# First expert stage of a four-layer transformer kernel: loop over chunks outside, experts inside, the experts' outputs summed in PSUM

### What does this kernel compute?

```python
def _L0_ffn_ref(tokens, gate_w, W1, b1, W2, b2):
    x = tokens.reshape(T, H)                                  # T = 4096, H = 128
    probs = jax.nn.softmax(x @ gate_w.T, axis=-1)
    top2_w, top2_idx = jax.lax.top_k(probs, 2)
    cap = int(CAPACITY_FACTOR * T / E)                        # E = 8
    counts = jnp.bincount(top2_idx.reshape(-1), length=E)
    keep = (counts <= cap).astype(x.dtype)
    comb = jnp.zeros((T, E), dtype=x.dtype).at[jnp.arange(T)[:, None], top2_idx].add(top2_w)
    comb = comb * keep[None, :]
    h = jax.nn.relu(jnp.einsum('th,ehf->tef', x, W1) + b1[None, :, :])
    y = jnp.einsum('teh,ehf->tef', h, W2) + b2[None, :, :]
    out = jnp.einsum('te,tef->tf', comb, y)
    return out.reshape(B, S, H)

x = _layernorm(x + _L0_attn_ref(x, ...), axis=-1)
x = _layernorm(x + _L0_ffn_ref(x, ...), axis=-1)
```

### What was edited?

The loops change places. For each chunk and each of the 8 experts, VectorE adds the first bias to the first product in PSUM and multiplies the sum with the weights' row (no weight is negative, so the weight may go in ahead of the relu). ScalarE takes the relu: the rounded high half for all experts, the unrounded value for six of them. The low half is made by GpSimd for these six and by VectorE for the other two (experts 1 and 5). The second products of all 8 experts of a chunk accumulate in one PSUM bank, which is started by one product of the second biases with the 8 rows of weights. The accumulator in SBUF, its two memsets and the 64 additions on GpSimd are gone. The norm of a chunk runs one and two chunks behind. The weights' rows are stored by chunk, so that one transfer brings the rows of all 8 experts for one chunk; the first chunk comes in four pieces. All experts' first and second matrices are loaded in one transfer and split ahead of the loop.

```diff
-        weight_rows = nc.dram_tensor(f"{name}_weight_rows", [NE, NC, NB, P], F32, kind="Internal").ap()
-        acc = sb("acc", [P, NC * CH])
+        weight_rows = nc.dram_tensor(f"{name}_weight_rows", [NC, E, NB, P], F32, kind="Internal").ap()
+        e_raw = sb("e_raw", [P, E, EW + 2])
+        wt = [sb(f"wt{i}", [P, E, CH]) for i in range(2)]
...
+        BANKS, BEHIND = 4, 4
+        LOW_DVE = (1, 5)
+        LOW_POOL = tuple(e for e in range(E) if e not in LOW_DVE)
...
             def _(sp):
+                def body(c, i, q):
+                    if not isinstance(c, int) or 0 < c < NC - 1:
+                        wait(sp, t_ready, c * E)
+                        sp.dma_start(flat(wt[1 - i], 0, E), spread(c + 1, 0, E)).then_inc(wt_loaded[1 - i], 16)
+                        wait(sp, down_done, (c - 1) * E + 1)
+                        load_rows(c + 1, 1 - i)
+                    if some(c - 2):
+                        norm.sp_save(sp, c - 2)
...
             def _(pool):
+                def body(c, i, q):
+                    for e in range(E):
+                        if e in LOW_POOL:
+                            k = LOW_POOL.index(e)
+                            pool.wait_ge(h_hi_ready, c * E + e + 1)
+                            settle(pool, net)
+                            pool.tensor_tensor(h_lo[e][:], h[k % 2][:], h_hi[e][:].bitcast(F32),
+                                               ALU.subtract).then_inc(lo_pool, 1)
+                    if some(c - 1):
+                        norm.pool_root(pool, c - 1)
...
-                pool.memset(acc[:, 0:NC * CH // 2], 0.0).then_inc(made, 1)
-                pool.memset(acc[:, NC * CH // 2:], 0.0).then_inc(made, 1)
...
-                def gather(q, i, b, k):
-                    c, n = b * CB + k, number(q, i, b, k)
-                    pool.wait_ge(yw_ready, n + 1)
-                    pool.tensor_tensor(acc[:, at(c)], acc[:, at(c)], yw[k % 2][:], ALU.add).then_inc(acc_ready, 1)
...
             def _(pe):
+                def up(c, e):
+                    wait(pe, t_ready, c * E + e + 1 - BANKS)
+                    product3(pe, H[e % BANKS][:], e_hi[:, e, W1:W1 + P], e_lo[:, e, W1:W1 + P],
                              net.x_hi[:, at(c)], net.x_lo[:, at(c)]).then_inc(h_full, 1)
+                def biases(i, c, q):
+                    pe.wait_ge(rows_loaded[i], 16 * q + 16)
+                    wait(pe, norm.y_staged, c - 1)
+                    pe.matmul(Y[i][:], b2[:], rows[i][:], start=True, stop=False)
+                def down(c, i, e):
+                    if e in LOW_POOL:
+                        pe.wait_ge(lo_pool, c * len(LOW_POOL) + LOW_POOL.index(e) + 1)
+                    else:
+                        pe.wait_ge(lo_dve, c * len(LOW_DVE) + LOW_DVE.index(e) + 1)
+                    product3(pe, Y[i][:], e_hi[:, e, W2:W2 + P], e_lo[:, e, W2:W2 + P], h_hi[e][:], h_lo[e][:],
+                             start=False, stop=e == E - 1).then_inc(down_done, 1)
+                def body(c, i, q):
+                    for e in range(E):
+                        up(c, e)
+                        if e < BEHIND:
+                            if some(c - 1):
+                                down(c - 1, 1 - i, e + E - BEHIND)
+                        else:
+                            if e == BEHIND:
+                                biases(i, c, q)
+                            down(c, i, e - BEHIND)
+                        if e == 4 and some(c - 2):
+                            norm.pe_turn_x(pe, c - 2, TX)
+                        if e == 6 and some(c - 1):
+                            norm.pe_turn_y(pe, c - 1, TY)
...
             def _(act):
+                def rounded(c, e):
+                    act.wait_ge(t_ready, c * E + e + 1)
+                    wait(act, down_done, (c - 1) * E + e + 1)
+                    if e in LOW_POOL:
+                        k = LOW_POOL.index(e)
+                        wait(act, lo_pool, c * len(LOW_POOL) + k - 1)
+                        act.activation(h[k % 2][:], t[e % BANKS][:], ACT.Relu)
+                    act.activation(h_hi[e][:], t[e % BANKS][:], ACT.Relu).then_inc(h_hi_ready, 1)
+                def body(c, i, q):
+                    for e in range(E):
+                        rounded(c, e)
+                        if e == 4 and some(c - 1):
+                            y(c - 1, 1 - i)
+                        if e == 4 and some(c - 2):
+                            norm.act_hi(act, c - 2, TX)
...
             def _(dve):
+                def weigh(c, i, q, e):
...
+                    dve.wait_ge(h_full, c * E + e + 1)
+                    wait(dve, h_hi_ready, c * E + e + 1 - BANKS)
...
+                    dve.scalar_tensor_tensor(out=t[e % BANKS][:], in0=H[e % BANKS][:], scalar=e_raw[:, e, B1:B1 + 1],
+                                             in1=wt[i][:, e, :], op0=ALU.add, op1=ALU.mult).then_inc(t_ready, 1)
+                def lower(c, e):
+                    dve.wait_ge(h_hi_ready, c * E + e + 1)
+                    settle(dve, net)
+                    dve.scalar_tensor_tensor(out=h_lo[e][:], in0=t[e % BANKS][:], scalar=0.0,
+                                             in1=h_hi[e][:].bitcast(F32), op0=ALU.max, op1=ALU.subtract).then_inc(lo_dve, 1)
+                def body(c, i, q):
+                    for e in range(E):
+                        weigh(c, i, q, e)
+                        if e - 1 in LOW_DVE:
+                            lower(c, e - 1)
+                        if e == 2 and some(c - 2):
+                            norm.dve_scale(dve, c - 2)
+                        if e == 5 and some(c - 2):
+                            norm.dve_lo(dve, c - 2, TX)
+                        if e == 7 and some(c - 1):
+                            norm.dve_norm(dve, c - 1, TY)
```

More of the change, by code:

```diff
@@ L2166, in experts_ffn @@
         sem = lambda n: ctx.sem(f"{name}_{n}")
-        norm = Norm(nc, ctx, net, name, last=last)
+        norm = Norm(nc, ctx, net, name)
         gate = Weights(nc, ctx, net, name, P)
-        weight_rows = nc.dram_tensor(f"{name}_weight_rows", [NE, NC, NB, P], F32, kind="Internal").ap()
-        acc = sb("acc", [P, NC * CH])
[L2171 to L2179, removed]
+        weight_rows = nc.dram_tensor(f"{name}_weight_rows", [NC, E, NB, P], F32, kind="Internal").ap()
+        e_raw = sb("e_raw", [P, E, EW + 2])
+        e_hi, e_lo = sb("e_hi", [P, E, EW], F32R), sb("e_lo", [P, E, EW], F32R)
+        b2 = sb("b2", [E, P])
+        rows = [sb(f"rows{i}", [E, CH]) for i in range(2)]
+        wt = [sb(f"wt{i}", [P, E, CH]) for i in range(2)]
+        t = [sb(f"t{i}", [P, CH]) for i in range(BANKS)]
+        h = [sb(f"h{i}", [P, CH]) for i in range(2)]
+        h_hi = [sb(f"h_hi{e}", [P, CH], F32R) for e in range(E)]
+        h_lo = [sb(f"h_lo{e}", [P, CH], F32R) for e in range(E)]
         used = [0]
@@ L2202, in experts_ffn @@
         ones = sb("ones", [P, P])
-        comb, comb_kept = sb("comb", [P, E, NT]), sb("comb_kept", [P, E, NT])
+        comb, comb_kept = sb("comb", [P, E, NT]), sb("comb_kept", [P, NC, E, NB])
         comb_t = sb("comb_t", [P, HALVES, P])
-        one_row = sb("one_row", [NT, P])
-        H = [ps(f"H{i}") for i in range(ROUND)]
+        H = [ps(f"H{i}") for i in range(BANKS)]
         TY, TX = ps("TY"), ps("TX")
@@ L2224, in experts_ffn @@
[L2224 to L2254, removed]
+        e_loaded, e_hi_ready, e_ready, b2_loaded = sem("e_loaded"), sem("e_hi_ready"), sem("e_ready"), sem("b2_loaded")
+        wt_first = [sem(f"wt_first{k}") for k in range(E // 2)]
+        wt_loaded, rows_loaded = [sem(f"wt_loaded{i}") for i in range(2)], [sem(f"rows_loaded{i}") for i in range(2)]
+        h_full, t_ready, h_hi_ready = sem("h_full"), sem("t_ready"), sem("h_hi_ready")
@@ L2256, in some, with pairs @@
+        lo_dve, lo_pool, down_done = sem("lo_dve"), sem("lo_pool"), sem("down_done")
+        STEPS, BEFORE_EXP, COUNTED = NC + 13, NC + 1, NC + 11
+        def pairs(eng, body):
+            body(0, 0, 0)
+            body(1, 1, 0)
+            with eng.Fori(1, NC // 2 - 1) as q:
+                body(2 * q, 0, q)
+                body(2 * q + 1, 1, q)
+            body(NC - 2, 0, NC // 2 - 1)
+            body(NC - 1, 1, NC // 2 - 1)
         def some(c):
@@ L2272, in next_expert, with load_rows, spread @@
[L2272 to L2279, removed]
+                def load_rows(c, i):
+                    sp.dma_start(rows[i][:], weight_rows[bass.ds(c, 1)].rearrange("a e j p -> e (a j p)")
+                                 ).then_inc(rows_loaded[i], 16)
+                def spread(c, e0, e1):
+                    part = weight_rows[bass.ds(c, 1), e0:e1].rearrange("a e j p -> a (e j p)")
+                    return part.broadcast_to([P, (e1 - e0) * CH])
@@ new lines, in flat @@
+                def flat(tile, e0, e1):
+                    return tile[:, e0:e1, :].rearrange("p e n -> p (e n)")
+                def body(c, i, q):
```

(141 more changed lines are left out.)

143 lines of the change are left out of this document (39 added, 104 removed).

### What did one profiled run look like?

One profiled execution on the slowest core, in us unless ns is written; L12 is line 12 of the kernel. 1 busy time (PEld: TensorE's weight loads), 2 busy tenths in 40 slices (PEclk: granted clock), 3 DMA queues, 4 the chain that ended last, 5 costly groups with the idle time before them and its releaser, 6 DMA issues. The chain is left out here.

```text
span 2325.8 us, 39091 instructions
## 1 busy us (share of the span) xinstructions
PE 1853.9 (80%) x11188; PEld 1366.2 (59%) x11188; DVE 1589.0 (68%) x4705; ACT 1250.2 (54%) x2205; POOL 932.7 (40%) x1279
## 2 busy tenths in 40 slices
PE   4888888488556999969999999948972877759992
PEld 3666666355344777736666666627851766537882
DVE  3888888478776565557777777736756676546766
ACT  2666666266243454436666656627865222138886
POOL 3777776289213444410011111143661023342662
PEclk9999999699666999979999999969985999969996
DMA  4111110042004455520011101025633000034653
GB/s 139 28 28 32 27 27 26 12 192 113 36 23 105 146 159 167 182 64 19 24 29 32 32 26 27 21 80 195 238 120 115 5 15 26 27 109 155 230 177 109
DMA packets 94240, 192.97 MB, mean 83 GB/s; under 512 B 15388, under 2 KB 54239, under 8 KB 86832
## 3 DMA queue, kind: packets, MB, share of 16 engines
q1 hardware_dynamic: 75856, 143.43, 19.2%
q0 software_dynamic: 18272, 48.21, 6.4%
HBM read 106.09 MB, written 57.72 MB: 70 GB/s over the span
## 5 line engine op out<-in xcount | busy, mean ns | idle before, releaser
L1075 ACT ACTIVATE L_attn_probs<-L_attn_SE 128x384 f32<-128x384 f32 (+1 forms) x640 | 331.2, 538 | 299.0 <-PE L_attn_SE L881 176.9
L351 POOL TENSOR_TENSOR rstd<-ve,m_half 128x4 f32<-128x4 f32 x48 | 52.1, 1084 | 668.7 <-DVE ve L345 668.4
L854 PE MATMUL L_attn_SM<-L_attn_k_head,L_attn_q_st 128*128 128x256 f32 (+2 forms) x1024 | 279.5, 347 | 41.1 <-DVE L_attn_mx L1188 16.7
L863 PE MATMUL L_attn_SE<-L_attn_qm_st,L_attn_k_head 128*128 128x256 f32 (+2 forms) x1024 | 281.1, 344 | 12.3 <-DVE L_attn_qm_st L1210 8.6
L1185 DVE TENSOR_REDUCE L_attn_mx<-L_attn_SM 128x1 f32<-128x512 f32 (+3 forms) x512 | 229.1, 484 | 63.4 <-PE L_attn_SM L873 60.3
L2764 POOL DMA_INDIRECT token_y<-L_ffn_ytok,L_ffn_home x184 | 196.8, 1070 | 160.5 <-DVE L_ffn_ytok L2980 113.4
L854 PEld LDWEIGHTS L_attn_SM<-L_attn_k_head,L_attn_q_st 128*128 128x128 f32 x1024 | 173.1, 193 | 114.7 <-DVE L_attn_mx L1188 43.3
L1188 DVE CUSTOM_DVE_ANT_0 L_attn_SM<-L_attn_SM,L_attn_max_mask 128x256 f32<-128x256 f32 (+1 forms) x512 | 187.2, 418 | 57.2 <-PE L_attn_SM L854 55.3
L3028 DVE TENSOR_TENSOR L_ffn_h_lo<-L_ffn_h,L_ffn_h_hi 128x512 fp32r<-128x512 f32 x216 | 150.7, 697 | 75.7 <-ACT L_ffn_h_hi L2870 71.8
L863 PEld LDWEIGHTS L_attn_SE<-L_attn_qm_st,L_attn_k_head 128*128 128x128 f32 x1024 | 166.4, 193 | 54.5 <-ACT L_attn_probs L1075 26.6
L2869 ACT ACTIVATE L_ffn_h<-L_ffn_H,L_ffn_ew 128x512 f32<-128x512 f32 x216 | 149.8, 694 | 84.6 <-PE L_ffn_H L488 77.7
(11 more groups left out here) (440 smaller groups left out, 4959.2 us busy)
## 6 DMA issues: line engine op xcount, KB each, us to landing
L_ffn_ew<-split_w SPq DMA_DIRECT2D x48, 1026.5 KB, 5.4
split_w<-es_both POOLq DMA_DIRECT2D x34, 512.0 KB, 4.9
slot_x<-es_zero SPq DMA_DIRECT2D x8, 2080.0 KB, 10.2
L_attn_k_head<-L_attn_k_st SPq DMA_DIRECT2D x256, 64.0 KB, 2.0
L_ffn_wt<-L_ffn_weight_rows SPq DMA_DIRECT2D x8, 2048.0 KB, 7.2
x_tok<-x_new SPq DMA_DIRECT2D x48, 256.0 KB, 2.3
L_ffn_xs<-slot_x SPq DMA_DIRECT2D x46, 260.0 KB, 4.5
es_raw<-in_L_ffn_w POOLq DMA_DIRECT2D x34, 256.0 KB, 4.6
```

The lines of the kernel that those rows point to most:

```text
L854: mm = pe.matmul(SM[s % 2][:, col:col + nb * P], q_st[g % 2][:, a * P:(a + 1) * P], k_head[g][:, r, b0 * P:(b0 + nb) * P], start=k == 0, s ...
L863: mm = pe.matmul(SE[s % NSE][:, col:col + nb * P], k_head[g][:, r, a * P:(a + 1) * P], qm_st[g % 2][:, b0 * P:(b0 + nb) * P], start=k == 0 ...
L1075: act.activation(probs[(g * N + s) % NP][:, lo:hi], SE[s % NSE][:, lo:hi], ACT.Exp).then_inc(exp_done, 1)
```

### How long did it take before?

| | before |
|---|---|
| time, median of 3 | 2337.8 us (2336.11 to 2338.9) |
| the profiled execution: its own time, its span | 2327.57 us, 2325.8 us |
| PE, DVE, ACT, POOL busy, share of the span | 80%, 68%, 54%, 40% |
| 472 to 582 us (110 us, experts 1 to 7): PE, DVE, ACT, POOL busy | 93.92, 97.81, 71.86, 105.17 us; clock 0.98 |
| 582 to 634 us (52 us, last expert and norms): PE, DVE, ACT, POOL busy | 24.59, 42.66, 13.51, 17.35 us; clock 0.66 |
| loads of the weights' rows (`L_ffn_wt`) | 8 of 2048.0 KB, 7.2 us from issue to landing |

### What did the forecast say?

GpSimd's additions bound seven experts, VectorE and a five-engine chain the eighth. First weighing 467 + eight chunks 120 + tail 15 = 602 us, 30 us earlier than 631.7; kernel forecast 2308 us, range 2293 to 2321.

### Did it help?

The kernel now needs 1.1% less time.

| | before | changed |
|---|---|---|
| time, median of 4 | 2336.95 us (2329.09 to 2338.9) | 2312.72 us (2304.02 to 2314.74) |
| ratio of the times | | 0.9891, 95% interval 0.9871 to 0.9911 |
| the profiled execution's span | 2325.8 us | 2310.9 us |
| the expert stage, first ScalarE instruction to the next stage's first instruction | 432.94 to 632.6: 199.7 us | 431.77 to 608.3: 176.5 us |
| first weighing by VectorE | 473.85 us | 468.34 us |

The kernel became 24.2 us faster by the medians, and the next stage begins 24.3 us earlier. The two profiled spans differ by 14.9 us only. What follows the stage took 1693 us in the one and 1703 us in the other execution, with the same instructions. The profiled execution of before took 2327.57 us, 9 us less than the median of its kernel; that of the changed kernel took 2312.64 us, its median.

A forecast was written before the change was run, and what follows sets the result against it.

The forecast's parts named there:

- The removed bottleneck: Expert stage before: GpSimd bounds seven of eight experts, adding 128x512 tiles without idle time, 1.82 us a tile; the additions go.
- The start: Start of the expert stage: first weighing at 467 us instead of 473.9, as the gate no longer waits for memsets.
- The chunk: Expert loop: TensorE 13.3 us, VectorE 12.7, GpSimd and ScalarE 11 each; waits lift a chunk to 15 us, eight to 120.
- The granted clock: TensorE in the expert loop: a 512-column matmul every 0.23 us, 48 in 11.1 us a chunk; no lower-clock term.
- The tail: After the last weighing: some 5 us of products and 10 us from staged output to low half, 15 us.
- The norms: Expert stage: norms of all chunks leave the eighth expert and spread over the chunks; VectorE's norm and split some 4.5 us each.
- The rival: Expert loop: cross-engine waits add up along in-order queues to 19 us a chunk, kernel 2340 us; same 0.03, slower 0.03.
- The rest of the kernel: Stages after the expert stage: they keep their work.

### Why was the prediction right?

The kernel was forecast at 2308 us and took 2312.7 us. The main cause of the gain is that GpSimd no longer adds every expert's 128x512 tile to an accumulator in SBUF. In the kernel before, GpSimd's row had 55 such additions of 1676 ns in 100 us and 0.4 us of idle time. With nothing changed but these additions, cut to 8 columns for seven of the eight experts, the kernel took 2309.4 us, a ratio of 0.9896 to before where the whole change has 0.9891, and the stage took 176.8 us where it takes 176.5 us with the whole change and took 199.7 us before. The parts are not the same: about 4 us of the whole change's gain are an earlier start, which the kernel with the short additions does not have.

- *The removed bottleneck.* The prediction named GpSimd as the bound of seven experts, and this held. A part of its cost came by way of VectorE: the low half, two operands in SBUF, took 1106 ns beside the additions and 733 ns without them, while the weighing with one operand in PSUM stayed at 740 to 749 ns. The Trainium skill, "SBUF — State Buffer", section "Who interferes with whom", says that a VectorE instruction with two SBUF inputs contends with a GpSimd instruction that reads SBUF, and one with at most one such input, outside the two-port modes, does not. By that rule, the trace agrees in both rows. The slowing went both ways: an addition took 1733 ns in the median and 1261 at the least. An estimate from these rows: additions of 1261 ns and the 0.19 us a tile of GpSimd's other work (10.7 us in that stretch of 100, for splitting the experts' matrices) make 1.45 us, little more than the 1.43 us that a tile took with the additions cut, where TensorE was busy for 69.99 of 70 us. So most of what the additions cost may have been this mutual slowing; no run parts it from their own length.
- *The start.* Forecast: first weighing at 467 us; measured 468.3. Before it was at 473.85. Without the two memsets of the accumulator the gate's first product came at 432.46 instead of 436.90 us, 1.2 us of which are the stage's earlier start in that execution. The first rows came 4.4 us after the issue of their load (463.91 to 468.34) instead of 7.1 us (466.77 to 473.85). VectorE then lost 1.6 us again between the first product and that issue, 31.45 against 29.87 us; its first step waited until 439.07 us for the gate's constant, whose transfer was now issued behind the load of all experts.
- *The chunk.* Forecast: 13.3 us of TensorE, lifted to 15 us by waits among four nearly level engines that run in order; measured 15.4 us, 123.4 us for eight. With the norms taken out of the loop a chunk took 12.5 us and TensorE was busy without a gap. With them TensorE was busy for 112.1 of the 123.4 us, 14.0 us a chunk, and idle for 1.4. The largest waits come before it transposes the normed activations (0.9 to 1.6 us in six chunks, 7.5 us in all), because VectorE's scaling comes behind a low half, and both are slow beside GpSimd: 1.32 us instead of 0.68, and 2.06 us instead of 1.11 for the four pieces. The engines were not level: VectorE was busy for 12.4 to 12.8 us of a middle chunk, as forecast (12.7), but GpSimd for 8.7 to 8.9 and ScalarE for 8.7 us, where the forecast had 11 for each. A subtraction on GpSimd took 1.31 us, not 1.7. So the waits were TensorE's for VectorE, and those of the other two cost little.
- *The granted clock.* The sum took TensorE at full clock and put nothing for a lower one. Two of the chunks in the middle were granted 0.89 and 0.80 and took 16.1 and 17.1 us, where three beside them at 1.00 took 15.0, 15.4 and 15.6. Over the mean of those three this is 2.5 us, most of the 3.4 us by which the eight chunks came out over the forecast 120. The last chunk ran at 0.76 too and took 14.5 us. With the transposes of the normed activations, their rounding and their low half placed two experts later, the loop had a mean clock of 0.96 instead of 0.89 and took 6.4 us less: TensorE was busy for 13.1 us a chunk instead of 14.0 with the same matmuls, and idle for 1.5 instead of 1.4; its last chunk, at 1.00, took 12.3 us. That the chunk came out near 15 us is in part luck: the waits had been put at 1.7 us and were 1.4, and the lower clock, put at nothing, added some 0.9.
- *The tail.* Forecast: 15 us from the last weighing to the last low half; measured 15.6 (591.7 to 607.3).
- *The norms.* The prediction put the spreading of the layer norms over the chunks and the end of the additions into one sum and did not ask what each is worth. The two traces suggest the spreading, since a tile took 1.82 us before and 1.93 us after. The runs say otherwise: norms inside the loop cost 23.9 us there, the lower clock included, and save 29.5 us behind it. With the norms put behind the loop again the stage took 5.5 us longer, and 7.8 us longer with VectorE's part of it written as a loop, of the 23 us that the whole change takes off it. These figures hold more than the spreading, as the kernel before ran its norms beside the last expert too, and these two run all of them behind it. That last kernel as a whole had a ratio of 0.9899 to before, which cannot be told from the 0.9891 of the whole change. What the end of the additions freed in the loop was spent there on the norms, and came back as the shorter tail.
- *The rival.* The prediction's strongest way to no gain was 19 us a chunk, by waits that add up across the engines' in-order queues. The longest chunk took 17.1 us, and TensorE's wait for the scaling was at most 1.6 us in a chunk, where some 6 us of waits were wanted.
- *The rest of the kernel.* It was forecast to keep its work, and did. After the stage the profiled execution took 9 us more than that of before with the same instructions, while the medians differ by 24.2 us, as the stage does. A single pair of spans would have told 14.9 us. Over the kernel before, the changed one and three of the trial kernels this part took 1688 to 1706 us with the same instructions; what moves it is open.

### What carries over to other kernels?

When a change removes a full engine's work and moves other work into the room, the paces before and after can be equal though the removal was the gain; cut the removed work alone in the old kernel, which takes a few lines, before the trace's arithmetic is believed. When a step is moved in an in-order queue to where its input is ready, add up the engine's idle time and its busy time apart: here the wait for one input went and one for another came (7.5, then 9.1 us), and the 6.4 us that eight chunks took less came with a higher granted clock. And compare stages, not only totals: a stage that took 5.5 us longer came with a total that was 29 us longer, for a reason in another layer.

### What did the runs show of the hardware?

- *Where a loop's instructions lie can cost more than what they do.* With the norms behind the loop, unrolled on VectorE, the attention of the third layer took 26 us more. VectorE stopped four times in 300 us, for 4.6 to 4.9 us, for nothing that the profile names, and one queue had 43 instruction loads in that layer instead of 22. Writing that chain, which belongs to the first layer, as a loop brought the third layer back from 807.6 to 781.2 us and its loads to 22. The Trainium skill, "Runtime: NRT & Kernel Launch", section "Instruction fetch mechanics", says that a taken branch to a target outside the window held on chip forces a fetch before execution goes on. By that rule, the trace agrees: the stops come once in a round of the loop, 70 us apart, and instruction loads begin in each of them. That the placement is what changed is inferred from these two kernels, and no third placement was tried.
- *GpSimd holds up more of VectorE than the instructions with two operands in SBUF.* Beside GpSimd's subtractions the norm's scaling of four 128x128 pieces took 2.06 us instead of 1.11. All of it fell on the first piece, which took 1.29 to 1.30 us in each of the six scalings in the loop and ended 0.08 to 0.09 us behind the subtraction beside it; the others took 0.33 to 0.34 us each, as all four did where GpSimd was idle. The small step ahead of the root took 687 ns on average instead of 170 ns.
